# Causal projections first, ScalarE and Pool alone in the split, halves of jobs with maxima between, and ends of the heads by a matmul

## Chip, cores and metric

One Trainium2 chip, all 8 cores, each with its own share of one problem. The metric is the device time in microseconds of the slowest core. Three runs of the kernel before gave a median of 816.97 us (816.54 to 817.37).

## What is computed

x is (4, 2048, 256), 16 heads of 16 channels. Both attentions work on the normalised x, and are added to it:

```python
xn = layernorm(x)
# first: causal, values are xn itself
att = softmax(where(tril, q @ k.T * hd**-0.5, -inf))
y1 = beta * att @ v + alpha * v - gamma * (running mean of v)
# second: two classes of tokens
sim = (qg_n * q_n).sum(-1).mean(-1)
sim = (sim - sim.min()) / (sim.max() - sim.min());  pos = sim > 0.9
# a token attends to the keys of its own class and to the 5 register tokens;
# register tokens get the mean of both classes' results
out = x + y1 + (y2 @ W_proj + b_proj)
```

The similarity takes its smallest and largest value over all tokens of all four batch entries, so each core projects the queries of all 8192 tokens.

## The kernel before

A core owns every second block of 128 queries of one batch entry (TQ = 1024) and all its 2048 keys. Its 16 heads are worked in groups of four, first the four groups of the causal attention (n = 0 to 3), then the four of the class attention (n = 4 to 7).

**Bfloat16 parts.** q and k are projected in float32 and each split into three bfloat16 parts (high, middle, low), so that scores come near float32. A *split job* is one 128x512 projection: TensorE makes four matmuls into a bank (L606), ScalarE copies it to bfloat16 (high, L619), VectorE subtracts (rest, L627), ScalarE copies the rest (middle, L634), Pool subtracts again (low, L641), and SP stores the parts to DRAM (L649, two transfers, 384 KB). There are 24 split jobs, 12 causal and 12 class. The ring of stored parts has `SPLIT_RING` = 4 places, that of the rests 2.

**Operands.** `load(n)` (L496) brings a group's parts back from DRAM with 12 transfers, 2.3 MB, into one of three buffers (`kt`, `qt`). `set_rows(buf)` (L1071) writes a buffer's constant rows with four transfers; it needs the buffer free. Buffers 1 and 2 hold the similarity's tokens at first, and in buffer 2 lay the class rows (`room`).

**Other jobs.** 16 similarity blocks ("x", L589), 8 value jobs ("v", L583), two rounds of dots and norms (L172, L184), and one "mean". After the second norms, `terms` computes the similarity on VectorE; `edges`, `ends`, `classes`, `key_classes` and `query_classes` find smallest and largest values and the rows that mask the classes. `ends` went through a cross-partition reduction on Pool (L1384).

**Maxima.** Ahead of the exp steps of a block of 512 queries, its maxima over the keys are found: an *item* is a pair of matmuls into two of three slots (L1182, on the diagonal also L1191) and two reductions on VectorE (L1439), 832 in all. Then `turn_max` turns them, and SP writes them into `qt` with eight small transfers (L1091).

**Steps.** An exp step is scores (L1247), exp on ScalarE (L1365, with the maxima inside the operands), and the product with the values two steps later (L1279). The third exp step needs all split jobs' rings free, because their room is part of `prob`.

**Order.** `attend_plan` writes one list of events; each engine walks through it in order and waits on semaphores. The main list is fixed (`JOBS`, then exp steps); items are merged into it by a beam search that weighs what is left on TensorE and VectorE, with durations and due times from constants (`EVENT_COST`, `LOADING`, `STORING`; 0.87 us for a similarity block). It knows no DMA queue. Before, jobs came in this order: causal splits 0 to 5, load 0, 8 similarity blocks, dots, a value job, norms, 8 similarity blocks, dots, 7 value jobs (norms after the first, `terms` and `reuse` after the second of them), causal splits with the mean among them, class splits. Until "mean" the jobs use three banks, then four. SP issues all transfers in the order of the list. At the event `reuse` it loads w_p, sets buffer 1's rows and issues load 1; buffer 2's rows are set later, load 2 is issued at the first exp step.

## Time and profile before

| | us |
|---|---|
| median of 3 runs | 816.97 |
| the profiled execution | 818.25 |
| its span (slowest core, 7) | 816.5 |
| TensorE busy | 749.0 |
| VectorE busy | 632.9 |
| ScalarE busy | 463.7 |
| Pool busy | 62.1 |
| first exp step's matmuls | from 239.3 on |

Spans of the eight cores lie between 807.9 and 816.5 us. The page gives one execution on core 7. Busy times are read per engine; an engine's idle time counts only where the next work of the path waits for it. The granted clock is TensorE's, as a share of its full 2.4 GHz. Times in rows are from the span's start.

### The profile page before, as it was taken

The page shows a single profiled execution, that of the slowest core. Times are in us where ns is not written, and L with a number is a line of the kernel's source. Part 1 is how long each engine was busy: PE and PEld are TensorE (multiplying, and loading weights), DVE is VectorE, ACT ScalarE, POOL GpSimd, SP SyncE. Part 2 cuts the span into 40 slices and gives each one's busy share as a digit, 9 for nine tenths or more (in the row PEclk, how much of TensorE's full clock was granted, in tenths as well). Part 3 has the DMA queues.
Part 4 walks back from the last instruction along what each step waited for, and adds up shares of the span by engine and source line. Part 5 has one row for each costly group of instructions (what it writes and reads, how often), then busy time and mean ns, then how long its engine had stood idle before and what let it go on. Part 6 is the DMA issues. An engine that isn't in the chain of part 4 may idle for free.

```text
span 816.5 us, 15651 instructions; the slowest of 8 cores (807.9 to 816.5 us)
## 1 busy us (share of the span) xinstructions
PE 749.0 (92%) x6462; PEld 262.0 (32%) x6462; DVE 632.9 (78%) x1167; ACT 463.7 (57%) x575; POOL 62.1 (8%) x61
## 2 busy tenths in 40 slices
PE   5889979848869999999999999999999999999997
PEld 2346424412323343332332323222322223222333
DVE  3994026784749989899999999999999999999012
ACT  1151312201547766667777676876777667767773
POOL 0561101001520000000000000000000000000000
PEclk9999989857979999999999999999999999999999
DMA  8722731810768061080340700061000000000000
GB/s 259 264 104 37 182 53 30 138 40 20 183 154 116 2 104 16 3 123 1 55 69 2 123 1 2 2 98 25 2 2 2 2 2 2 1 1 1 3 20 33
DMA packets 27168, 46.51 MB, mean 57 GB/s; under 512 B 6392, under 2 KB 17152, under 8 KB 26968
## 3 DMA queue, kind: packets, MB, share of 16 engines
q1 hardware_dynamic: 27096, 45.50, 27.3%
q8 instruction: 51, 0.84, 0.4%
q14 instruction: 21, 0.17, 0.1%
HBM read 32.48 MB, written 10.51 MB: 53 GB/s over the span
## 4 chain that ended last, share of the span: by engine, by line
PE 70%; DVE 10%; ACT 4%; DMA 3%; issue 2%; SPq 1%; POOL 1%; ACTq 0%; DVEq 0%
PE att_o_ps L1279 23%; PE att_score L1247 18%; PE att_slot L1182 14%; DVE att_part_max L1439 7%; ACT prob L1365 3%; PE att_score L606 3%; PE att_score L589 2%; PE att_score L583 2%; DMA ops_qt<-q_parts 1%; PE att_slot L1325 1%; PE att_slot L1315 1%; DVE prob L627 1%; PE att_slot L1191 1%; PE att_slot L1207 1%; DMA k_parts<-prob 1%
## 5 line engine op out<-in xcount | busy, mean ns | idle before, releaser
L1439 DVE TENSOR_REDUCE att_part_max<-att_slot 128x1 f32<-128x512 f32 (+1 forms) x832 | 506.4, 663 | 64.1 <-PE att_slot L1191 36.8
L1365 ACT ACTIVATE prob<-att_score 128x1024 f32<-128x1024 f32 (+1 forms) x452 | 395.5, 929 | 160.0 <-PE att_score L1247 132.9
L1247 PE MATMUL att_score<-ops_qt,ops_kt 60*128 60x512 bf16 (+7 forms) x1792 | 224.7, 357 | 3.1 <-ACTq L633 1.1
L1182 PE MATMUL att_slot<-ops_kt,ops_qt 58*128 58x512 bf16 (+1 forms) x832 | 162.7, 388 | 43.8 <-DVE att_part_max L1439 37.8
L1279 PE MATMUL att_o_ps<-prob,v_f 128*17 128x512 f32 x1024 | 135.1, 598 | 0.0
L1182 PEld LDWEIGHTS att_slot<-ops_kt,ops_qt 58*128 58x128 bf16 x832 | 40.2, 93 | 256.0 <-DVE att_part_max L1439 236.9
L1247 PEld LDWEIGHTS att_score<-ops_qt,ops_kt 60*128 60x128 bf16 (+1 forms) x1792 | 77.1, 95 | 95.9 <-ACT prob L1365 41.2
L1279 PE MATMUL att_o_ps<-prob,v_a 128*17 128x512 f32 (+3 forms) x768 | 80.6, 491 | 0.0
L619 ACT CAST prob<-att_score 128x512 bf16<-128x512 f32 x24 | 14.0, 583 | 60.8 <-PE att_score L606 49.8
L627 DVE TENSOR_TENSOR prob<-att_score,prob 128x512 f32<-128x512 f32 x24 | 16.6, 690 | 34.0 <-ACT prob L619 28.4
L332 PE MATMUL cls_bank<-ops_kt,w_p 128*128 128x512 f32 x64 | 32.8, 670 | 5.6 <-DMA ops_kt<-in_x_t 4.6
L641 POOL TENSOR_TENSOR prob<-prob 128x512 bf16<-128x512 f32 x24 | 27.9, 1165 | 89.6 <-ACT prob L634 82.6
L634 ACT CAST prob<-prob 128x512 bf16<-128x512 f32 x24 | 14.8, 618 | 31.6 <-DVE prob L627 31.6
L589 PE MATMUL att_score<-ops_kt,w_p 128*128 128x512 f32 x64 | 32.4, 646 | 0.1
L606 PE MATMUL att_score<-prob,w_f 128*128 128x512 f32 x48 | 29.1, 744 | 0.0
L1279 PEld LDWEIGHTS att_o_ps<-prob,v_f 128*17 128x17 f32 x1024 | 17.3, 95 | 36.1 <-issue 33.3
L606 PE MATMUL att_score<-prob,w_a 128*128 128x512 f32 x48 | 26.4, 700 | 1.2 <-PEq L228 1.2
L1345 ACT ACTIVATE ops_qt<-att_score 128x512 f32<-128x512 f32 x16 | 9.6, 597 | 28.7 <-PE att_score L589 28.6
L1549 DVE RECIPROCAL att_inv<-att_slot 128x16 f32<-128x16 f32 (+1 forms) x20 | 4.7, 234 | 23.4 <-PE att_slot L1325 21.2
L332 PEld LDWEIGHTS cls_bank<-ops_kt,w_p 128*128 128x128 f32 x64 | 13.3, 214 | 25.0 <-issue 17.1
L1407 POOL TENSOR_TENSOR base<-base,att_y_sb 128x256 f32<-128x256 f32 x8 | 5.8, 726 | 189.9 <-DVE att_y_sb L1550 189.9
L1279 PEld LDWEIGHTS att_o_ps<-prob,v_a 128*17 128x17 f32 x768 | 12.8, 95 | 20.5 <-issue 15.0
(154 smaller groups left out, 440.6 us busy)
## 6 DMA issues: line engine op xcount, KB each, us to landing
ops_kt<-in_x_t SPq DMA_DIRECT2D x16, 512.0 KB, 6.6
k_parts<-prob SPq DMA_DIRECT2D x32, 192.0 KB, 3.1
ops_kt<-k_parts SPq DMA_DIRECT2D x16, 384.0 KB
ops_kt<-k_parts SPq DMA_DIRECT2D x16, 256.0 KB
q_parts<-prob SPq DMA_DIRECT2D x16, 192.0 KB, 3.0
ops_qt<-q_parts SPq DMA_DIRECT2D x16, 192.0 KB
prob<-in_x_own SPq DMA_DIRECT2D x1, 2048.0 KB, 14.1
ops_kt<-k_parts SPq DMA_DIRECT2D x16, 128.0 KB
```

The costliest lines, as they stand in the source:

```text
L332: mm = nc.tensor.matmul(out[:, :], w_c[:, k, m * P:(m + 1) * P], xb[blk][:, k, :], start=(k == 0), stop=(k == KC - 1))
L583: mm = nc.tensor.matmul(out[:, t * C:(t + 1) * C], xn_t[:, k, at:at + P], const["w_f"][:, k, 2 * C:3 * C], start=(k == 0), stop=(k == KC - 1))
L589: mm = nc.tensor.matmul(out, similar["w_c"][:, k, m * P:(m + 1) * P], similar["xb"][blk][:, k, :], start=(k == 0), stop=(k == KC - 1))
L606: mm = nc.tensor.matmul(out, w[:, k, at:at + P], tokens, start=(k == 0), stop=(k == KC - 1))
L627: nc.vector.tensor_tensor(spl["rest"][:, s % REST_RING, :], bank, spl["split"][:, s % SPLIT_RING, high, :], ALU.subtract).then_inc(spl["re ...
L634: nc.scalar.copy(spl["split"][:, s % SPLIT_RING, 1, :], spl["rest"][:, s % REST_RING, :])\
L641: nc.gpsimd.tensor_tensor(spl["split"][:, s % SPLIT_RING, low, :], spl["rest"][:, s % REST_RING, :], spl["split"][:, s % SPLIT_RING, 1, :] ...
L1182: mm = nc.tensor.matmul(slots[:, (k + par) % SLOTS, 0:w], qt[n % BUFS][rows, 2 * a, q0:q0 + P], kt[n % BUFS][rows, 2 * a, kb * QB:kb * QB ...
L1247: mm = nc.tensor.matmul(pair[:, par, lo:QB], kt[n % BUFS][rows, 2 * a + part, j * P:(j + 1) * P], qt[n % BUFS][rows, 2 * a + part, i * QB ...
L1279: mm = nc.tensor.matmul(o_ps[32 * h:32 * h + VW, lo:QB], v[:, j, h0 + h, :], prob[:, s % PRING, h, lo:QB], start=(j == 0), stop=(s in last ...
L1365: nc.scalar.activation(prob[:, s % PRING, heads, lo:QB], score[:, banks, lo:QB], ACT.Exp, scale=SCALE).then_inc(exp_done, 1)
L1439: nc.vector.tensor_reduce(maxima[:, par, a, t, kb:kb + 1], slots[:, (k + par) % SLOTS, 0:w], AX.X, ALU.max).then_inc(slot_used, 1)
```

## The change

- **Order of jobs.** All 12 causal splits come first; load 0 stays behind the sixth. Then similarity blocks with the first three value jobs, two class splits, the mean, five class splits and five value jobs in turn, five class splits. `terms` and `reuse` follow the second norms at once.
- **Split.** From the seventh split (`DIRECT` = 6) VectorE takes no part: ScalarE copies the bank in float32 (`whole`, two places) and in bfloat16, which frees the bank; Pool subtracts twice, and the middle, low and store of a split come one split later in each engine's order. After the last job `flush` ends the last split.
- **Halves.** Split and value jobs are two events, `begin` and `job`, each two of four matmuls, so that an item can come between. `ITEMS_FROM` goes: items may start as soon as load 0 is due.
- **Operands.** A load's first half (part 0, eight transfers plus masks) has a semaphore of its own, for which the items wait; the exp steps wait for the other half too. `reuse` sets rows of buffers 1 and 2, then loads 1. Load 2 is issued after the first class split, when all causal parts are stored. The scratch rows leave buffer 2 for `y_f`, `o_sb` and a new tile.
- **Ends.** The largest values of the 16 rows are put on a diagonal, spread by a matmul with ones (`spread`) and reduced on VectorE, in place of Pool's reduction.
- **Masks** are stored in `flush`; load 4 waits for them.
- **Constants.** The planner's `LOADING` and `STORING` change, and half a job costs 0.865.

```diff
 def load(sp, ops, n, parts, masks):
...
-def loads_before(n):
-
-    return sum(16 * 2 * (6 + 2 * (m // GPB == CLASS)) for m in range(n % BUFS, n + 1, BUFS))
+    for part, loaded in ((0, ops["main_loaded"][buf]), (1, ops["rest_loaded"][buf])):
+        for par in range(2):
+            for which, dst in (("k", kt), ("q", qt)):
+                for run in RUNS[which]:
...
 
-JOBS = (splits_of(CAUSAL)[:FIRST] + similarity_jobs(2) + VALUE_JOBS[:1] + similarity_jobs(3) + VALUE_JOBS[1:]
-        + splits_of(CAUSAL)[FIRST:FIRST + 2] + [("mean",)] + splits_of(CAUSAL)[FIRST + 2:] + splits_of(CLASS))
+def alternating(splits, values):
+    return [job for pair in zip(splits, values) for job in pair]
+
+
+JOBS = (splits_of(CAUSAL) + similarity_jobs(2) + VALUE_JOBS[:1] + similarity_jobs(3) + VALUE_JOBS[1:3]
+        + splits_of(CLASS)[:2] + [("mean",)] + alternating(splits_of(CLASS)[2:7], VALUE_JOBS[3:])
+        + splits_of(CLASS)[7:])
+IN_HALVES = [job[0] in ("k", "q", "v") for job in JOBS]
...
-    nc.scalar.copy(spl["split"][:, s % SPLIT_RING, 1, :], spl["rest"][:, s % REST_RING, :])\
-      .then_inc(spl["mid_made"], 1)
+def split_from_bank(nc, act, spl, s, bank, bank_free):
+
+    x = s - DIRECT
+    if x >= WHOLE_RING:
+        act.wait_ge(spl["rest_pooled"], x - WHOLE_RING + 1)
+    nc.scalar.copy(spl["whole"][:, x % WHOLE_RING, :], bank).then_inc(spl["whole_made"], 1)
+    act.wait_ge(spl["stored"][s % SPLIT_RING], 32 * (s // SPLIT_RING))
+    nc.scalar.copy(split_place(spl, s, 0), bank).then_inc(bank_free, 1)
+
+
+def split_rest_pooled(nc, pool, spl, s, bank_free, turns):
+
+    x = s - DIRECT
+    pool.wait_ge(spl["low_made"], s - REST_RING + 1)
+    pool.wait_ge(spl["whole_made"], x + 1)
+    pool.wait_ge(bank_free, turns)
+    nc.gpsimd.tensor_tensor(spl["rest"][:, s % REST_RING, :], spl["whole"][:, x % WHOLE_RING, :],
+                            split_place(spl, s, 0), ALU.subtract).then_inc(spl["rest_pooled"], 1)
+
+
+def split_mid(nc, act, spl, s):
+    if s < DIRECT:
+        act.wait_ge(spl["rest_made"], s + 1)
+    else:
+        act.wait_ge(spl["rest_pooled"], s - DIRECT + 1)
+    nc.scalar.copy(split_place(spl, s, 1), spl["rest"][:, s % REST_RING, :]).then_inc(spl["mid_made"], 1)
 
 
 def split_low(nc, pool, spl, s):
...
-ITEMS_FROM = 14
-EVENT_COST = {"edges": 2.4, "ends": 1.2, "classes": 1.9, "key_classes": 2.1, "query_classes": 1.4}
+EVENT_COST = {"edges": 2.4, "ends": 1.7, "classes": 1.9, "key_classes": 2.1, "query_classes": 1.4}
 FULL, ROWS_TILED, COLS_TILED = 0, 1, 2
 SWITCH, DRAIN, RELEASE = 0.105, 0.17, 0.05
-LOADING, TURNING, STORING = 12.0, 7.5, 2.3
+LOADING, TURNING, STORING = 9.0, 7.5, 3.1
...
     stream.append(("turn_max", turn))
 
-    after = {SPLITS[FIRST - 1]: ["load"], ("x", 11, 1): ["dots2"], VALUE_JOBS[0]: ["norms2"], ("x", 15, 1): ["dots3"],
-             VALUE_JOBS[1]: ["norms3"], VALUE_JOBS[2]: ["terms", "reuse"], ("mean",): ["edges"],
-             SPLITS[FIRST + 2]: ["ends"], SPLITS[FIRST + 3]: ["classes"], SPLITS[FIRST + 4]: ["key_classes"],
-             SPLITS[FIRST + 5]: ["query_classes"]}
+    after = {SPLITS[FIRST - 1]: [("load", 0)], ("x", 11, 1): [("dots2",)], VALUE_JOBS[0]: [("norms2",)],
+             ("x", 15, 1): [("dots3",)], VALUE_JOBS[1]: [("norms3",), ("terms",), ("reuse",)],
+             SPLITS[CAUSAL_SPLITS]: [("load", 2)], ("mean",): [("edges",)], SPLITS[CAUSAL_SPLITS + 3]: [("ends",)],
+             SPLITS[CAUSAL_SPLITS + 4]: [("spread",)], SPLITS[CAUSAL_SPLITS + 5]: [("classes",)],
+             SPLITS[CAUSAL_SPLITS + 6]: [("key_classes",)], SPLITS[CAUSAL_SPLITS + 7]: [("query_classes",)],
...
     main = []
     for job in range(len(JOBS)):
+        if IN_HALVES[job]:
+            main.append(("begin", job))
...
-                        set_rows(2)
+                    if job in SPLIT_NUMBER and SPLIT_NUMBER[job] != DIRECT:
+                        store_parts(sp, spl, SPLIT_NUMBER[job] - (SPLIT_NUMBER[job] > DIRECT), parts)
+                elif event[0] == "flush":
+                    store_parts(sp, spl, len(SPLITS) - 1, parts)
+
...
 
                     sp.wait_ge(dots_done, 2)
                     sp.wait_ge(norms_done, 2)
                     sp.dma_start(const["w_p"][:, :, :], ins["w_proj"]).then_inc(w_p_in, 16)
                     set_rows(1)
-                    sp.wait_ge(ops_set, 16 * 8)
+                    set_rows(2)
+                    sp.wait_ge(ops_set, 16 * 12)
                     load(sp, ops, 1, parts, masks)
                 elif event[0] == "load":
 
-                    wait_stored(sp, spl, FIRST)
-                    sp.wait_ge(ops_set, 16 * 4)
-                    load(sp, ops, 0, parts, masks)
+                    wait_stored(sp, spl, FIRST if event[1] == 0 else CAUSAL_SPLITS)
+                    if event[1] == 0:
...
 
-                        sp.wait_ge(ops_set, 16 * 4 * BUFS)
...
                     if first:
-                        pe.wait_ge(loaded[n % BUFS], loads_before(n))
+                        pe.wait_ge(main_loaded[n % BUFS], main_loads(n))
...
                             pe.wait_ge(rows_in, ROWS_DMA * main)
+                            if i == 0:
+                                pe.wait_ge(rest_loaded[n % BUFS], rest_loads(n))
...
+                elif kind in ("begin", "job"):
                     x = event[1]
+                    if kind == "job" and IN_HALVES[x]:
+                        project_tokens(nc, const, xn_t, similar, JOBS[x], score[:, JOB_BANKS[x], :], 1)\
+                          .then_inc(job_made, 1)
+                        continue
...
+                          .then_inc(job_made, 1)
+                elif kind == "spread":
+                    pe.wait_ge(ends_apart, 2)
+                    nc.tensor.matmul(slots[:, event[1] % SLOTS, 0:2 * H], const["ones"][0:H, :],
+                                     apart[:, :, :].rearrange("p e h -> p (e h)"), start=True, stop=True)\
+                      .then_inc(slot_made, 1)
...
                     if JOBS[x] in SPLIT_NUMBER:
-                        split_high(nc, act, spl, SPLIT_NUMBER[JOBS[x]], bank)
-                        split_mid(nc, act, spl, SPLIT_NUMBER[JOBS[x]], job_free[JOB_BANKS[x]])
+                        s = SPLIT_NUMBER[JOBS[x]]
+                        if s < DIRECT:
+                            if s >= SPLIT_RING:
+                                act.wait_ge(spl["stored"][s % SPLIT_RING], 32 * (s // SPLIT_RING))
+                            split_high(nc, act, spl, s, bank)
+                            act.wait_ge(spl["rest_made"], s + 1)
+                            act.sem_inc(job_free[JOB_BANKS[x]], 1)
+                            split_mid(nc, act, spl, s)
+                        else:
+                            split_from_bank(nc, act, spl, s, bank, job_free[JOB_BANKS[x]])
+                            if s > DIRECT:
+                                split_mid(nc, act, spl, s - 1)
...
-                    pool.wait_ge(ends_made, 1)
-                    nc.gpsimd.partition_all_reduce(both[:, :], ends[:, :], P, bass.bass_isa.ReduceOp.max)\
-                      .then_inc(ends_shared, 1)
+                    x = event[1]
+                    if JOBS[x] in SPLIT_NUMBER:
+                        s = SPLIT_NUMBER[JOBS[x]]
+                        if s < DIRECT:
+                            split_low(nc, pool, spl, s)
+                        else:
+                            split_rest_pooled(nc, pool, spl, s, job_free[JOB_BANKS[x]], JOB_TURNS[x] + 1)
+                            if s > DIRECT:
+                                split_low(nc, pool, spl, s - 1)
...
                 elif kind == "ends":
-                    dve.wait_ge(ends_set, 1)
-                    nc.vector.tensor_reduce(ends[0:H, :], edge, AX.X, ALU.max).then_inc(ends_made, 1)
+                    chain.link(nc.vector.tensor_reduce(ends[:, :], edge, AX.X, ALU.max))
+                    for e in range(2):
+                        nc.vector.tensor_scalar(apart[:, e, :], shape_const(const, "ident")[0:H, 0:H],
+                                                ends[:, e:e + 1], None, ALU.mult).then_inc(ends_apart, 1)
+                elif kind == "spread":
+                    nc.vector.tensor_reduce(both[:, :], slots[:, k % SLOTS, 0:2 * H]
+                                            .rearrange("p (e h) -> p e h", e=2), AX.X, ALU.max).then_inc(slot_used, 1)
+                    dve.wait_ge(slot_used, k + 1)
```

## Rows read from the trace of the kernel before

**Rows 1.** The page, busy time, share of the span, instructions of each engine.

```profile
PE 749.0 (92%) x6462; PEld 262.0 (32%) x6462; DVE 632.9 (78%) x1167; ACT 463.7 (57%) x575; POOL 62.1 (8%) x61
```

**Rows 2.** Windows by stage: busy us (count) of each engine, granted clock, DMA share, GB/s.

```profile
150.00:182.30 32.30, 18.87 (x76) 5.33 (x76) 26.24 (x43) 2.57 (x5) 2.31 (x2) 0.65 0.53 89
182.30:239.30 57.00, 43.15 (x121) 15.82 (x119) 31.27 (x62) 18.01 (x31) 17.92 (x16) 0.83 0.45 111
239.30:294.00 54.70, 54.30 (x602) 20.17 (x606) 48.55 (x94) 39.75 (x53) 2.88 (x3) 0.95 0.40 63
...
578.00:667.00 89.00, 87.26 (x886) 25.22 (x884) 85.22 (x152) 63.66 (x68) 0.00 (x0) 1.00 0.01 2
```

**Rows 3.** The same for the maxima's line L1439: VectorE busy (count), clock, DMA share, GB/s.

```profile
111.00:239.30 128.30, 54.52 (x95) 0.82 0.40 83
...
757.00:816.50 59.50, 0.00 (x0) 0.97 0.06 19
```

**Rows 4.** Waits of TensorE, 240 to 757 us: us, times, longest.

```profile
PE att_slot L1182 <- DVE att_part_max L1439: 10.5, 26, 0.8
```

**Rows 5.** The chain that ended last, 108 to 262 us: start, length, what.

```profile
111.27 3.71 PE att_score L589 x4
...
115.64 1.91 PE att_score L589 x4
117.55 0.32 PE att_slot L1182 x2
```

**Rows 6.** Timeline of VectorE: start, busy, line, count, idle before and what ended it.

```profile
111.31 0.76 DVE L1439 TENSOR_REDUCE att_part_max<-att_slot 128x1 f32<-128x256 f32 x2 [23.44 <-PE att_slot L1191]
...
117.91 1.29 DVE L1439 TENSOR_REDUCE att_part_max<-att_slot 128x1 f32<-128x512 f32 x2 [0.94 <-PE att_slot L1182]
...
141.31 3.34 DVE L191 RECIPROCAL att_y_sb<-att_y_sb 128x512 f32<-128x512 f32 x1
...
148.19 0.48 DVE L1468 MEMSET att_o_ps<- 128x512 f32 x1 [0.18 <-DVE sim_term L193]
...
195.65 0.16 DVE L1480 TENSOR_TENSOR att_width<-att_both 128x1 f32<-128x1 f32 x1 [5.18 <-POOL att_both L1384]
```

**Rows 7.** Groups by line, the passes of a split: busy, mean ns of one.

```profile
L627 DVE TENSOR_TENSOR prob<-att_score,prob 128x512 f32<-128x512 f32 x24 | 16.6, 690 | 34.0 <-ACT prob L619 28.4 <-POOL prob L641 3.3 <-issue 2.0
...
L641 POOL TENSOR_TENSOR prob<-prob 128x512 bf16<-128x512 f32 x24 | 27.9, 1165 | 89.6 <-ACT prob L634 82.6 <-issue 7.0
```

**Rows 8.** Timelines, 87 to 111 us, of SP, ScalarE, TensorE; the DMA share.

```profile
87.98 0.62 ACT L634 CAST prob<-prob 128x512 bf16<-128x512 f32 x1 [0.84 <-DVE prob L627]
...
93.36 1.29 SPq L505 DMA_DIRECT2D ops_kt<-k_parts  x3
...
110.67 0.40 PE L1182 MATMUL att_slot<-ops_kt,ops_qt 58*128 58x256 bf16 x2 [4.59 <-DMA ops_qt<-q_parts]
109.00:111.00 2.00, 0.33 (x6) 0.28 (x6) 0.00 (x0) 0.00 (x0) 0.00 (x0) 0.50 0.12 17
```

**Rows 9.** Landing of the qr transfers (by tile), and of the output's stores (DMA issues).

```profile
DMA to landing us min/median/max: 8.2/10.1/12.5
out<-base SPq DMA_DIRECT2D x8, 128.0 KB, 1.9
```

**Rows 10.** Timelines of SP and ScalarE around the two later row sets.

```profile
138.01 0.65 SPq L1077 DMA_DIRECT2D ops_kt<-y_f  x1
...
147.40 1.24 SPq L505 DMA_DIRECT2D ops_kt<-k_parts  x3
...
218.75 0.64 SPq L1077 DMA_DIRECT2D ops_kt<-y_f  x1
...
223.50 3.33 SPq L649 DMA_DIRECT2D q_parts<-prob  x2
226.88 5.07 SPq L1091 DMA_DIRECT2D ops_qt<-att_turned  x8
229.24 0.59 ACT L619 CAST prob<-att_score 128x512 bf16<-128x512 f32 x1 [4.56 <-DMA q_parts<-prob]
```

More of the change, by code:

```diff
@@ L597, in project_tokens @@
         return mm
-    which, half, m, tb = job
-    w = const["w_a" if half == CAUSAL else "w_f"]
+    which, kind, m, tb = job
+    w = const["w_a" if kind == CAUSAL else "w_f"]
     at = C * (which == "k") + m * P
-    for k in range(KC):
+    for k in halves:
         if which == "k":
@@ L838, in put_main @@
         kind = event[0]
-        if kind == "job":
+        if kind == "begin":
+            pace.emit(*event)
+            pace.matmuls(FULL, 0.865, pace.banks[JOB_BANKS[event[1]]])
+        elif kind == "job":
             put_job(pace, event[1])
```

174 lines of the change are left out of this document (96 added, 78 removed).

## Prediction

> **What bounds the kernel now.** I read the page's busy shares first, then the busy time by stage, then the waits inside the stages. TensorE is busy 92% of 816.5 us, VectorE 78% [rows 1]; the average hides two regimes. From the first exp step at 239.3 us on, TensorE is 98 to 99% busy in the stretches shown, beside a VectorE at 89 to 96% [rows 2] until 757 us, where no maximum is left [rows 3]; there TensorE waits only 10.5 us for VectorE in all [rows 4]. Before that the main loop's entrance is slow: from 150 to 239.3 us TensorE is busy 62 of 89.3 us, at a granted clock of 0.65 and 0.83 [rows 2], and at the lower of its two levels, 1.2 GHz, the same four matmuls take 3.71 us instead of 1.91 [rows 5]. The change touches almost only what lies ahead of 239.3 us. Behind it the same matmuls stay. So I predict the start of the first exp step and how many maxima are done by then. Before, these are 239.3 us and 95 reductions, 48 pairs [rows 3].
>
> **Prices.** A similarity block costs TensorE 1.91 us at full clock [rows 5]; so does a split projection, which has the same four matmuls, and value, dots and norms jobs, which move as many columns, cost the same. A pair of maxima costs TensorE 0.32 us [rows 5], a little more with a diagonal, and VectorE 1.29 us at 512 columns and 0.76 at 256 [rows 6]. A pass of a split costs VectorE 0.69 and Pool 1.165 us [rows 7], ScalarE 0.62 us [rows 8].
>
> **Removed.** 18 subtractions leave VectorE: 18 x 0.69 = 12.4 us [rows 7]. With them goes its in-order waiting for ScalarE's high copy. The cross-partition reduction on Pool, for which VectorE waits 5.18 us [rows 6], becomes one tiny matmul and a reduction, 0.5 to 1 us. Halving a job adds no matmul; it lets a pair of maxima in every 0.96 us. Half a job plus a pair is 0.96 + 0.33 = 1.29 us of TensorE against 0.85 to 1.38 us of VectorE: both nearly full. Before, a whole job lay between pairs, and VectorE had some 0.95 us free ahead of each pair [rows 6].
>
> **Added.** ScalarE gets a third pass per split, 18 x 0.6 = 11 us. It was busy 18.0 of 57 us [rows 2], so that is covered. Pool gets 18 x 1.165 = 21 us more and then needs 2.33 us a split. Twelve class splits take it 28 us; with value jobs and maxima between, TensorE needs 1.91 + 2 x 0.33 = 2.57 us a job, so Pool is hidden but for the last splits (0 to 3 us). The Trainium skill's GPSIMD Engine Reference, under "Key points", says that VectorE is structurally about twice as fast for elementwise work; here the ratio is 1.165/0.69 = 1.7, the row decides. By the page's factor the Pool would need 2.8 us a split, and the last splits would cost some 3 us more.
>
> **What is moved, and past which queue.** This carries the forecast. All stores, operand loads and row sets are issued by SP, in event order. A load is 12 transfers of 2.3 MB: issued from 93.36 to some 99.2 us (the first three in 1.29), and TensorE, which waits for it, goes on at 110.67, 17.2 us after the first issue [rows 8]; the data itself is through by 109.2 (a DMA share of 0.12 from 109 to 111 us), 14.8 us or 155 GB/s. What is issued behind a load lands behind it: the twelve small qr transfers (4 to 12 KB) behind load 2 took 8.2 to 12.5 us, where a 128 KB store into an idle queue takes 1.9 us [rows 9]. And the q store behind the row set of 218.75 to 223.5 us made ScalarE wait 4.56 us [rows 10]. The Trainium skill's DMA: Bandwidth & Descriptors, under "Queues, rings and completion order", says that each engine consumes its ring in order, though a later transfer may complete its write first; the qr row agrees with the first half.
>
> Before, load 0 is followed by similarity blocks, which store nothing. Afterwards causal splits 6 to 11 follow at once, and the ring holds four. Splits 6 to 9 pass; split 10 waits for the store of split 6, which SP issues behind load 0. Store 6 is issued at about 99.3 and lands at 109.2 + 2.5 (384 KB at 155 GB/s) + 1 = 112.8 (bounds 103, if it overtakes, to 114). ScalarE ends split 5's middle copy at 88.6 (87.98 + 0.62) [rows 8]; split 6's two copies end at 89.9 and free job 9's bank; jobs 9 to 12 take 4 x 1.91 us, and TensorE stops at 97.6 us. Job 13 needs split 10's bank, free after a high copy at 113.5. The planner opens the first maxima only after jobs 15 or so, as it charges 0.87 us for a similarity block, and knows no queue. So TensorE idles 16 us here, against the 4.6 us before [rows 8], and the maxima start at 119, not 111.3.
>
> From 113.5 there are 21 units until the second norms: 21 x 1.91 = 40.1, some 18 pairs x 0.33 = 6, slow clock 2 (as behind 110.67 [rows 5]): the event "reuse" comes at R = 161.6 us. Before it was at 137.6, just ahead of the first row set.
>
> At R, SP now sets two buffers' rows. One set took 138.0 to 147.4 us [rows 10]; the second adds 7.4 us (its 9.4 less 2 of latency): load 1 is issued at R + 17 and lands at R + 34 (main half from R + 26 on). Store 11 is issued behind it and lands at R + 36. Load 2 waits for that store, and lands at R + 53. The store of class split 12 is behind load 2: R + 54.8 = 216.4 us. Class split 16 needs that slot of the ring. The TensorE work free of it: v2, two splits, mean (not before `terms`, 7.4 us of VectorE, as from 141.31 to 148.7 us [rows 6]), then six jobs of 2.57 us up to 188 us; the next one waits for the bank of split 15, whose high copy waits for store 11 (197); after two jobs the banks are full again until 217. ScalarE, in order, holds the value copies behind the blocked high copy; SP holds nothing that could come earlier. These two stalls, 9 and 14 us, take back what the halves win.
>
> After 217.0: one job at slow clock, 4.2 us, and six of 2.57 us: 236.6; then a high copy, 0.6: the first exp step can start at 237.3 us, 2.0 us earlier than before. Pairs done: 18 by R, 12 to 188, 4 to 203, 14 to the end, less one for the class steps: 47 (bounds 40 to 55), against 48. A missing pair costs TensorE 0.4 us: +0.4 us. If the main loop is paced by VectorE it costs 1.38 us.
>
> **Sum.** The profiled run took 818.25 us, 816.5 of it span, and 1.28 above the median 816.97. 816.5 - 2.0 + 0.4 = 814.9 us of span, 816.65 with the 1.75 around it, 815.4 at the median's level. The flush behind the last job ends with a store at some 242 us, ahead of the third exp step that needs it (four exps and 4 us later than the first); uncovered it costs 0 to 3 us. The masks' five transfers are waited for by SP ahead of load 4 and by ScalarE at the second output copy, both some 20 us away. Nothing in the main loop is credited: the loads of groups 3 on hang on the same exp steps, and VectorE's lead at the start is the same.
>
> **Rivals.** (a) The stores do not wait, or the waits fall where the order has other work. Without the queue, job 13 starts at 103, R is 152, no stall follows, and 44 us of alternating halves end at 208: 31 us earlier, about 786 us. For it: VectorE's free time and the granted clock of 0.65. Against it: the qr and the q store rows. If one of the two jams alone holds, 10 to 15 us of this come true: about 802. (b) Slower: VectorE paces the main loop, and the later first maxima (119 against 111) and the stalls, in which nothing runs because every queue is in order, leave only 40 pairs done: 8 x 1.38 = 11 us, less 2.0 at the start: about 826. For it: VectorE at 96% from 578 to 667 us with TensorE at 98% [rows 2] and TensorE's 10.5 us of waits are VectorE's [rows 4]. It decides from about 47 pairs downward. The eight row transfers of a block's maxima (226.88 to 231.95 us [rows 10]) falling between class stores can add 5 us. (c) The change does what it says, but the Pool is the pace: 2.33 us x 18 would show as ScalarE waiting for Pool; with 47 us in 130 it cannot add over 5 us.
>
> **Chances.** The worked sum with its bounds (808 to 823): 0.45. (a) in full, 0.12; in part, 0.23. (b) 0.17, (c) 0.03. A difference under 0.2%, 1.6 us, can't be told from no change here. The sum's own range gives a third faster, a third same, a third slower; with (a) on one side and (b) and (c) on the other: faster 0.50, same 0.15, slower 0.35. Eight in ten: from 790 (most of (a)) to 827 (b).
>
> **What would show it.** A gap of TensorE of some 15 us from 97.6 us with ScalarE waiting for a DMA of k_parts proves the first jam; its absence proves (a). SP's second row set some 17 us ahead of load 1, and a ScalarE wait of over 10 us for a q or k store ahead of the fifth class split prove the second. The first exp step at 237 us and 94 reductions done prove the sum; a first exp step before 225 us refutes it. (b) shows as more than 10.5 us of TensorE waiting for VectorE between the first exp step and the last maximum. VectorE must show no subtraction in the class splits, and no wait for Pool. My order of events beyond job 12 is reasoned from the planner's rules, not seen; if it puts maxima ahead of job 13, they start at 103, half of load 0, and 8 us come back.

## The result and the profile after

The changed kernel takes 834.61 us (median of 4 runs, 833.38 to 836.84) where the kernel before took 817.01 beside it: a ratio of 1.0221 (95% interval 1.0202 to 1.0239). It is slower, and outside the predicted range. The profiled execution spans 833.4 us on core 4, 16.9 more than before. In some executions of most of these kernels some cores show a granted clock of about 0.81 over 100 us or more and take 10 us or more longer; below, times and the *core median* (median span of the cores without such a stretch: 829.5 us for this kernel, 811 to 812 for the one before) leave them out.

The page's busy line, which answers to [rows 1]: VectorE has 16 us less, Pool 20 more, and the span is longer all the same.

```profile
PE 747.8 (90%) x6464; PEld 259.7 (31%) x6464; DVE 616.8 (74%) x1152; ACT 471.9 (57%) x593; POOL 82.3 (10%) x77
```

Windows by stage, columns as in [rows 2], with the new first exp step (233.8 us) as a bound:

```profile
150.00:182.30 32.30, 28.11 (x122) 12.52 (x120) 21.90 (x31) 8.90 (x16) 9.74 (x10) 0.95 0.53 83
182.30:233.80 51.50, 32.03 (x105) 12.71 (x105) 23.11 (x43) 15.45 (x30) 18.16 (x17) 0.80 0.72 153
233.80:294.00 60.20, 54.90 (x586) 19.59 (x586) 48.41 (x95) 39.10 (x52) 5.11 (x5) 0.91 0.10 23
578.00:667.00 89.00, 86.18 (x872) 24.86 (x870) 85.12 (x153) 63.08 (x68) 0.00 (x0) 1.00 0.01 2
```

TensorE stands 19.5 of 51.5 us ahead of the exp steps, and 5 of the first 60 behind them, where it stood 0.4 of 54.7 before [rows 2].

The same for the maxima's line, now L1531, which answers to [rows 3]:

```profile
111.00:160.30 49.30, 21.81 (x38) 0.96 0.07 19
160.30:194.60 34.30, 5.91 (x10) 0.88 0.81 134
194.60:211.90 17.30, 2.58 (x4) 0.70 0.98 198
211.90:233.80 21.90, 14.05 (x24) 0.88 0.44 114
...
233.80:771.00 537.20, 462.03 (x757) 0.98 0.15 27
771.00:833.40 62.40, 0.00 (x0) 1.00 0.05 19
```

And the kernel before over the same last part (L1439):

```profile
239.30:753.00 513.70, 451.86 (x738) 0.99 0.20 32
```

On the slowest core of each trace, the exp steps start 5.5 us earlier, but 76 reductions (38 pairs) are done by then instead of 95 (48). The last maximum ends at 771.0 instead of 753.0; what follows it is 62.4 us, before 63.5. All of the loss lies between: 537.2 us against 513.7.

Timelines of SP, ScalarE and TensorE, 92 to 234 us (start, busy, idle before and what ended it):

```profile
92.44 0.83 SPq L507 DMA_DIRECT2D ops_kt<-k_parts  x2
...
98.02 16.34 SPq L687 DMA_DIRECT2D k_parts<-prob  x8
110.08 0.58 ACT L656 CAST prob<-att_score 128x512 bf16<-128x512 f32 x1 [15.73 <-DMA k_parts<-prob]
110.71 9.10 PE L607 MATMUL att_score<-ops_kt,w_p 128*128 128x512 f32 x16 [14.37 <-ACT prob L656]
...
160.25 0.36 SPq L1180 DMA_DIRECT2D w_p<-in_w_proj  x1
...
176.62 0.78 SPq L507 DMA_DIRECT2D ops_kt<-k_parts  x2
...
182.18 1.29 SPq L687 DMA_DIRECT2D q_parts<-prob  x2
193.98 0.78 SPq L507 DMA_DIRECT2D ops_kt<-k_parts  x2
...
199.80 15.70 SPq L687 DMA_DIRECT2D k_parts<-prob  x8
193.93 0.59 ACT L656 CAST prob<-att_score 128x512 bf16<-128x512 f32 x1 [14.66 <-DMA q_parts<-prob]
211.23 0.58 ACT L656 CAST prob<-att_score 128x512 bf16<-128x512 f32 x1 [15.23 <-DMA k_parts<-prob]
194.56 3.78 PE L624 MATMUL att_score<-prob,w_f 128*128 128x512 f32 x4 [8.85 <-ACT prob L656]
211.87 3.78 PE L624 MATMUL att_score<-prob,w_f 128*128 128x512 f32 x4 [9.84 <-ACT prob L656]
```

Each of the three loads (92.4, 176.6, 194.0) is followed in SP's queue by a store; the high copy that needs the store's place in the ring waits some 15 us, and TensorE behind it 14.4, 8.9 and 9.8. These are the predicted jams.

Waits of TensorE from the first exp step to the last maximum, which answer to [rows 4]:

```profile
PE att_slot L1241 <- DVE att_part_max L1531: 16.1, 29, 0.8
PE att_score L1308 <- DMA ops_qt<-att_turned: 6.4, 3, 2.7
```

And the timelines of SP, TensorE and ScalarE there:

```profile
241.62 8.64 SPq L1207 DMA_DIRECT2D ops_qr<-q_parts  x12
250.31 18.20 SPq L1149 DMA_DIRECT2D ops_qt<-att_turned  x16
...
293.03 0.80 SPq L507 DMA_DIRECT2D ops_kt<-k_parts  x2
...
300.59 4.90 SPq L1149 DMA_DIRECT2D ops_qt<-att_turned  x8
256.50 1.05 PE L1308 MATMUL att_score<-ops_qt,ops_kt 60*128 60x512 bf16 x8 [2.71 <-DMA ops_qt<-att_turned]
312.81 1.05 PE L1308 MATMUL att_score<-ops_qt,ops_kt 60*128 60x512 bf16 x8 [1.58 <-DMA ops_qt<-att_turned]
465.18 1.94 ACT L1451 ACTIVATE prob<-att_score 128x1024 f32<-128x1024 f32 x2 [7.90 <-PE att_score L1308]
```

With fewer pairs done ahead, a block's maxima end later, and its turned rows are issued behind the qr transfers (250.3) and behind load 3 (300.6); TensorE waits for them. At 465 us ScalarE has stood 7.9 us: from 456.5 on, TensorE's list holds almost nothing but maxima, and six times it waits 0.2 to 0.8 us for VectorE. The prediction's sign of rival (b), more than 10.5 us of TensorE waiting for VectorE, is there: 16.1 us.

### The profile page after: what moved, and what is told of

It reads as the page before. It is cut to its first block, busy times and chain, and to the rows that moved or that the text cites. A ratio compares the mean times of both kernels' runs of the same rounds, so it can differ in the third digit from the quotient of the medians.

```text
span 833.4 us, 15661 instructions; the slowest of 8 cores (826.7 to 833.4 us)
## 1 busy us (share of the span) xinstructions
PE 747.8 (90%) x6464; PEld 259.7 (31%) x6464; DVE 616.8 (74%) x1152; ACT 471.9 (57%) x593; POOL 82.3 (10%) x77
## 4 chain that ended last, share of the span: by engine, by line
PE 66%; DMA 7%; DVE 7%; SPq 5%; ACT 3%; issue 2%; POOL 0%; ACTq 0%; POOLq 0%
PE att_o_ps L1340 21%; PE att_score L1308 18%; PE att_slot L1241 13%; DVE att_part_max L1531 6%; PE att_score L607 4%; DMA k_parts<-prob 3%; ACT prob L1451 2%; PE att_score L624 2%; DMA ops_qt<-att_turned 2%; SPq L507 2%; DMA q_parts<-prob 2%; SPq L1149 1%; SPq L1135 1%; PE att_slot L1399 1%; PE att_slot L1389 1%
## 5 line engine op out<-in xcount | busy, mean ns | idle before, releaser
L1531 DVE TENSOR_REDUCE att_part_max<-att_slot 128x1 f32<-128x512 f32 (+1 forms) x832 | 506.4, 663 | 117.2 <-PE att_slot L1241 57.3
L1308 PE MATMUL att_score<-ops_qt,ops_kt 60*128 60x512 bf16 (+7 forms) x1792 | 227.5, 361 | 9.4 <-DMA ops_qt<-att_turned 6.4
L1241 PE MATMUL att_slot<-ops_kt,ops_qt 58*128 58x512 bf16 (+1 forms) x832 | 160.5, 382 | 19.4 <-DVE att_part_max L1531 17.1
L1340 PE MATMUL att_o_ps<-prob,v_a 128*17 128x512 f32 (+3 forms) x768 | 82.3, 502 | 0.0
L607 PE MATMUL att_score<-ops_kt,w_p 128*128 128x512 f32 x64 | 32.4, 642 | 14.4 <-ACT prob L656 14.4
L656 ACT CAST prob<-att_score 128x512 bf16<-128x512 f32 x18 | 10.7, 592 | 45.7 <-DMA k_parts<-prob 31.0
L665 POOL TENSOR_TENSOR prob<-spl_whole,prob 128x512 f32<-128x512 f32 x18 | 21.4, 1191 | 65.1 <-ACT prob L656 64.7
L624 PE MATMUL att_score<-prob,w_a 128*128 128x512 f32 x48 | 22.9, 636 | 1.7 <-PEq L228 1.2
L607 PEld LDWEIGHTS att_score<-ops_kt,w_p 128*128 128x128 f32 x64 | 12.0, 202 | 28.3 <-ACT prob L656 15.2
L654 ACT COPY spl_whole<-att_score 128x512 f32<-128x512 f32 x18 | 10.6, 587 | 17.6 <-PE att_score L624 17.4
## 6 DMA issues: line engine op xcount, KB each, us to landing
ops_qt<-q_parts SPq DMA_DIRECT2D x16, 192.0 KB, 10.5
```

The lines of the kernel that those rows point to most:

```text
L607: mm = nc.tensor.matmul(out, similar["w_c"][:, k, m * P:(m + 1) * P], similar["xb"][blk][:, k, :], start=(k == 0), stop=(k == KC - 1))
L624: mm = nc.tensor.matmul(out, w[:, k, at:at + P], tokens, start=(k == 0), stop=(k == KC - 1))
L656: nc.scalar.copy(split_place(spl, s, 0), bank).then_inc(bank_free, 1)
L665: nc.gpsimd.tensor_tensor(spl["rest"][:, s % REST_RING, :], spl["whole"][:, x % WHOLE_RING, :], split_place(spl, s, 0), ALU.subtract).then ...
L1241: mm = nc.tensor.matmul(slots[:, (k + par) % SLOTS, 0:w], qt[n % BUFS][rows, 2 * a, q0:q0 + P], kt[n % BUFS][rows, 2 * a, kb * QB:kb * QB ...
L1308: mm = nc.tensor.matmul(pair[:, par, lo:QB], kt[n % BUFS][rows, 2 * a + part, j * P:(j + 1) * P], qt[n % BUFS][rows, 2 * a + part, i * QB ...
```

## Experiments

Sixteen kernels, each from the changed one unless named otherwise. First exp step, reductions left at it, end of the last maximum and time behind it are medians over the cores of the profiled execution that have no stretch at 0.81 (for three_undone over all eight); the core median is over all runs, with the number of cores that it counts. Cores differ by up to 10 us within one execution, so only medians are compared here. Lines in fences are of one core: the slowest, but core 2 of load0_behind and pairs48, core 0 of load2_late and core 4 of rows_pool.

| kernel | first exp step | left | last maximum | us each | behind it | core median (cores) |
|---|---|---|---|---|---|---|
| before | 237.3 | 738 | 751.0 | 0.696 | 62.1 | 811-812 |
| changed | 232.0 | 757 | 767.6 | 0.707 | 62.1 | 829.5 (32 of 32) |
| load0_behind | 225.7 | 757 | 761.1 | 0.708 | 61.8 | 824.6 (26 of 40) |
| load2_late | 218.4 | 757 | 760.2 | 0.715 | 62.0 | 822.1 (8 of 32) |
| rows_pool | 230.5 | 757 | 772.2 | 0.714 | 62.1 | 833.2 (24 of 40) |
| pairs48 | 243.1 | 738 | 757.5 | 0.697 | 62.0 | 820.3 (22 of 32) |
| three_undone | 232.6 | 738 | 759.6 | 0.714 | 62.1 | 802.7 (16 of 72) |
| stores_pool | 205.3 | 754 | 744.9 | 0.716 | 61.9 | 807.4 (32 of 40) |
| stores_pool_paced | 229.7 | 726 | 737.8 | 0.700 | 71.6 | 810.7 (78 of 96) |
| queue_known | 270.4 | 673 | 744.6 | 0.705 | 92.5 | |
| old_order | 208.3 | 746 | 731.6 | 0.700 | 61.9 | 793.6 (38 of 48) |
| old_stores_pool | 210.7 | 746 | 737.5 | 0.707 | 62.0 | 800.0 (34 of 40) |
| old_no_halves | 202.9 | 770 | 742.7 | 0.700 | 62.0 | 806.0 (64 of 64) |
| old_dve | 206.8 | 766 | 741.4 | 0.698 | 62.0 | 804.0 (72 of 80) |
| old_allreduce | 212.0 | 744 | 737.3 | 0.707 | 62.2 | 799.0 (28 of 32) |
| old_load2_late | 195.1 | 747 | 716.8 | 0.698 | 62.1 | 779.2 (32 of 32) |
| old_pairs48 | 211.3 | 738 | 726.1 | 0.697 | 62.9 | 788.4 (32 of 32) |
| old_both | 200.3 | 738 | 714.6 | 0.697 | 63.7 | 777.7 (24 of 32) |

From the first exp step on every one of them takes 0.70 to 0.72 us for each reduction left. After the last, those with up to 48 pairs done at the step take 62 to 64 us.

**load0_behind**, **load2_late**: one load moved past the stores that it held up.

```diff
- elif event[0] == "load":
+ elif event[0] == "load" and event[1] == 2:
...
+ if job == SPLITS[CAUSAL_SPLITS - 1]:
+     wait_stored(sp, spl, FIRST)
+     load(sp, ops, 0, parts, masks)
```

> SP alone is changed: it issues load 0 behind the store of split 10 and not behind that of split 5; the order of events on the other engines is that of the changed kernel. Theory (queue): the gap of 14.4 us from 96.3 us goes; the first maxima, behind the fifth similarity block, then wait for load 0, whose main half lands at about 112 us, some 5.5 us of waiting; the second norms come about 8 us earlier and all that follows too: 825 to 828 us against 834.6. Rival (the maxima's pace alone sets the end, the gap hides behind them): the first maximum moves from 120 to 112 us, so nearly the same number by another way; told apart by the first exp step, which stays at 234 us under the rival only if something else bounds it. Rival (the gap is not the queue's): the wait for k_parts stays and the time is 834.

Load 0 is issued behind split 10's store. 833.4 and 831.1 us, core median 824.6 (changed: 829.5). The step comes 6 us earlier, and 5 to 6 come through to the end. The jam of 14.4 us is gone, but TensorE now waits 9.2 us for load 0 itself; the theory had the mechanism and hoped for 8 us.

```diff
- SPLITS[CAUSAL_SPLITS]: [("load", 2)], ("mean",): [("edges",)],
+ ("mean",): [("edges",)],
...
  if event[1] == 0:
+     load(sp, ops, 2, parts, masks)
```

> Load 2 is issued at the first exp step, as in the kernel before, and not behind the first class split; the order of events is otherwise the same. Theory (queue): the third gap (9.8 us, ScalarE waiting 15.2 us for k_parts from 196 us) goes with 2 us of slow clock, the second (8.9 us, behind load 1) stays; the rows of the second block of maxima now lie behind load 2 in the queue and the fourth block of exps waits some 6 us for them instead of 2.7: in all 825 to 830 us. Rival: loads do not hold up what is behind them in the ring, only SP's own waiting does: then the gap shortens to SP's issue time of 5.8 us and the rows are not late, 820 us.

Core median 822.1, from 8 cores: 7.4 us saved, of 13.6 us at the step, as the theory had it. Load 2 now stands ahead of the qr transfers and the second block's rows, for which TensorE waits 8.9 us once.

**stores_pool**: the stores of splits 6 to 23 leave SP's queue.

```diff
  split_low(nc, pool, spl, s - 1)
+ store_parts(pool, spl, s - 1, parts)
```

> The stores of splits 6 to 23 are issued by Pool, right behind its low part, and not by SP behind the loads; order of events unchanged. Theory (queue): all three gaps of the entrance go, 14.4, 8.9 and 9.8 us, and some 4 us of slow clock behind them: the first exp step comes at about 197 us, and the end at 795 to 800 us, if the main loop keeps its length of 599.6 us. Rival (VectorE paces the main loop): only 39 pairs lie ahead of the first exp step in any case, so the length of the main loop stays and the number is the same; it would be longer if maxima are the limit from the first exp step on: up to 815. Rival (issue on Pool is slow): Pool needs more than 2.6 us a split and becomes the pace of the twelve class splits; 820 or more, with ScalarE waiting for Pool.

812.0 and 814.1 us. The jams go (TensorE's gaps):

```profile
102.83 3.78 PE L608 MATMUL att_score<-ops_kt,w_p 128*128 128x512 f32 x4 [5.85 <-ACT prob L657]
110.30 7.54 PE L608 MATMUL att_score<-ops_kt,w_p 128*128 128x512 f32 x12 [3.69 <-ACT prob L657]
```

and the DMA issues from 90 to 115 us (KB each, median us to landing) show that a store no longer queues behind the whole load, though it shares the engines with it:

```profile
k_parts<-prob POOLq DMA_DIRECT2D x8, 192.0 KB, 7.9
ops_kt<-k_parts SPq DMA_DIRECT2D x2, 384.0 KB, 10.3
```

So SP's ring was the cause of the jams. The Trainium skill's DMA: Bandwidth & Descriptors, under "Queues, rings and completion order", says that a DMA engine takes turns between the queues that it has work for; these rows agree. But of the 26.7 us won at the step, 22.7 reach the last maximum: only one pair more is done by then, and each reduction left takes 0.716 us instead of 0.707. The rival's bound (up to 815) holds, the theory's 795 to 800 doesn't.

**rows_pool**: the turned rows issued by Pool instead of SP.

```diff
- sp.dma_start(qt[n % BUFS][at:at + 1, 2 * a, i * QB:(i + 1) * QB],
+ pool.dma_start(qt[n % BUFS][at:at + 1, 2 * a, i * QB:(i + 1) * QB],
```

> The small transfers that write the turned maxima into the operands are issued by Pool and not by SP, so that they neither wait for SP's other issues nor lie behind a load in SP's ring. Entrance unchanged. Theory (queue in the main loop too): TensorE's waits for the turned rows at 256, 311 and 424 us (2.7, 1.6 and 2.1 us) go, and the slow clock behind them: 826 to 829 us. Rival (the main loop is longer because fewer maxima lie ahead of each block, VectorE being the pace): the waits move to VectorE, 832 to 835 us.

Core median 833.2, 4 us slower: TensorE still waits 6.4 us for the rows, 3 times. Pool's timeline shows that the edit did not free them:

```profile
246.25 1.04 POOL L1490 COPY ops_qr_exp<-ops_qr 128x1024 bf16<-128x1024 bf16 x1 [14.78 <-DMA ops_qr<-q_parts]
247.23 4.11 POOL L1476 DMA_DIRECT2D ops_qt<-att_turned  x8
```

VectorE turns the first rows at 236.1 us, but Pool, in its own order, first waits for the qr transfers and issues the rows 11 us later. In the changed kernel the first rows are turned at 241.8 and issued by SP at 250.3, behind the qr transfers: that wait is the queue's. The other two blocks' rows are issued 0.3 us after they are turned (300.3 and 409.8), each right behind a load; whether late making or the load ahead makes TensorE wait there, this run can't tell.

**pairs48**: 48 pairs instead of 39 ahead of the first exp step.

```diff
+ if s == 0 and a == 0 and sum(e[0] == "item" for e in stream[:pace.items]) < 48:
+     return False
```

> Edit: the planner may not place the first exponential step before 48 pairs of maxima are placed (the changed kernel has 39); nothing else. Of the nine pairs that this adds, four land beside the class half's splits and five or six behind the last one. Theory A (what costs is the count of pairs at the first exponential step, because VectorE paces the main loop: 513.7 us for its last 737 reductions before the change, 537.1 us for 756 after, 0.70 us each): the first exponential step comes about 7 us later, at 241, nine pairs fewer are left (19 reductions, 13 us), the 8 us in which ScalarE stands at 457 to 465 is gone, and some of the waits for turned rows with it, 820 to 827. Theory B (the count is beside the point, the main loop is long for another reason): the 7 us are added, 838 to 842.

823.7 us, core median 820.3. The step comes 11 us later and the last maximum 10 us earlier. Windows of its maxima's line, and TensorE's waits over the same stretch:

```profile
248.00:763.00 515.00, 452.16 (x739) 1.00 0.15 26
PE att_slot L1243 <- DVE att_part_max L1533: 11.9, 29, 0.8
```

That is the kernel before's 513.7 us for 738: with the pairs back, the main loop is the old one, the waits for turned rows are gone and so is the stop at 465 us. Theory A holds, though the step came 11 us later and not 7.

**stores_pool_paced** and **queue_known**: the planner counts SP's queue, as here for the turned rows and so for loads, qr transfers and stores, and 1.9 us for a similarity block; with the stores on Pool it puts 53 pairs ahead of the step, with the stores on SP 81.

```diff
- pace.rows = {**pace.rows, u: read + TURNING}
+ pace.queue = max(pace.queue, read) + 5.5
+ pace.rows = {**pace.rows, u: pace.queue + 2.0}
```

> Edit: the stores of splits 6 to 23 issued by Pool behind the low part (as in stores_pool, 812 to 814), and a planner that knows what a similarity block really takes (1.9 us), that SP's queue holds a load, the class offsets and the turned rows one behind the other, and that a store takes 4.5 us; it then puts 53 pairs ahead of the first exponential step instead of 39. Theory A (two causes, both needed: stores behind loads in SP's ring, and too few pairs ahead of the main loop): first exponential step 206 + 14 pairs of 0.6 to 1.2 us = 215 to 222, then 726 reductions of 0.70 us and 5 us of waits for rows, last maximum at 728 to 735, 790 to 798. Theory B (TensorE has no slack left once the jams are gone, so that pairs only move): 808 to 815, as stores_pool.

> Edit: stores stay on SP; only the planner learns that stores queue behind loads in SP's ring and that a load holds the ring 15 us, so that it fills the stalls with maxima: 81 pairs ahead of the first exponential step. The jams themselves stay. Theory A (the stalls are harmless if VectorE works in them; VectorE was idle 62 of the 124 us between 110 and 233.8): the first exponential step at 240 to 250, 670 reductions left (467 us), so that VectorE is no longer the pace and TensorE is; by TensorE's 577 us of before less 33 pairs of about 0.5 us, 800 to 812. Theory B (what counts is when the exponential steps start, not what VectorE has done by then): 840 and more.

Theory A misses in both, and the numbers are theory B's. stores_pool_paced: 814.0 to 820.1 us, core median 810.7. Beside stores_pool, the 14 pairs cost 24 us ahead of the step and save 32 from there to the last maximum, but behind it the kernel now takes 72 us instead of 62: TensorE has work left over. queue_known: 849.7 to 851.0; on the core shown the step comes at 273.3 us, and just ahead of it:

```profile
0.00:272.00 272.00, 93.06 (x158) 0.82 0.52 118
```

158 reductions are done, but in a stall the in-order queues run out of pairs too (14.2 us before 229.2), and the clock is 0.82. From the step to the end its core 3 (266.9 to 834.1) takes 567 us, where the kernel before takes 577: 33 more pairs save 10 us, 0.3 each, about what a pair costs TensorE [rows 5]. That past 48 pairs TensorE bounds the main loop is argued from this; the planner was changed in both kernels too.

**old_order**: the jobs in the order of before; splits, halves and ends stay changed.

```diff
+ JOBS = (splits_of(CAUSAL)[:FIRST] + similarity_jobs(2) + VALUE_JOBS[:1] + similarity_jobs(3)
+         + VALUE_JOBS[1:] + splits_of(CAUSAL)[FIRST:FIRST + 2] + [("mean",)]
+         + splits_of(CAUSAL)[FIRST + 2:] + splits_of(CLASS))
```

> Edit: the order of the jobs is put back (six causal splits, all similarity blocks and value projections, then the other six causal splits and the class half's); the splits by ScalarE and Pool, the halves and the ends by a matmul stay. The planner then puts 43 pairs ahead of the first exponential step. Theory A (the order makes the jams, its gain was the 5.5 us, and the pairs make the loss): no stall of 14 us at the first load, first exponential step near 238, five pairs fewer than before the change (7 us) and one row transfer behind a load: 820 to 828. Theory B (it is the order alone that loses): 812 to 817. Theory C (the splits without VectorE lose by themselves, since Pool's two passes of 1.17 us pace a split where one did before): first exponential step at 245 or later, 830 and more.

797.5 to 798.3 us, a ratio to before of 0.9767 (0.9750 to 0.9785): all three theories were too slow. The order costs 36 us of core median (829.5 less 793.6), the rest of the change gains 18. Windows:

```profile
80.00:110.00 30.00, 29.02 (x104) 11.82 (x103) 2.37 (x5) 10.16 (x18) 3.47 (x3) 1.00 0.75 155
110.00:150.00 40.00, 37.40 (x193) 17.96 (x191) 31.75 (x55) 9.76 (x17) 3.78 (x6) 1.00 0.41 64
150.00:181.00 31.00, 29.56 (x97) 9.99 (x96) 28.04 (x44) 13.21 (x25) 20.13 (x18) 1.00 0.77 156
181.00:194.00 13.00, 0.00 (x0) 0.00 (x0) 1.67 (x5) 0.52 (x2) 0.00 (x0) 0.57 1.05 203
194.00:210.00 16.00, 13.30 (x41) 4.28 (x41) 9.79 (x18) 11.13 (x23) 15.29 (x14) 0.81 0.51 137
```

Load 0 passes beside similarity blocks, TensorE is 95% busy at full clock to 181 us, and VectorE 90% from 150 on. One jam is left, and it is load 2's:

```profile
194.12 3.78 PE L623 MATMUL att_score<-prob,w_f 128*128 128x512 f32 x4 [13.16 <-ACT prob L655]
```

**old_stores_pool**: old_order with the edit of stores_pool.

> Edit: old_order (798) with the stores of splits 6 to 23 issued by Pool. In old_order one stall is left: load 2 holds SP's ring at 175.9 to 181.4, the store behind it lands at about 193, and TensorE stands 13.2 us before 194.1. Theory A (SP's ring is the cause of that stall too): the stall is gone, the first exponential step comes 8 to 12 us earlier than 210, and since VectorE has fewer idle stretches then, 3 to 6 us of it are lost again in the main loop: 786 to 792. Theory B (VectorE paces it all, and what is won ahead of the main loop with the same 43 pairs is lost in it, as 27 us became 20 in stores_pool): 795 to 800.

803.0 to 806.1 us: worse by 6, beyond both theories. Issuing costs Pool some 1.3 us a split on top of its 2.3, and ScalarE waits 14.6 us for Pool and still 16.8 for stores; the step comes 2 us later, and another 4 us are lost behind it, which stays open.

**old_no_halves**: old_order with whole jobs.

```diff
- IN_HALVES = [job[0] in ("k", "q", "v") for job in JOBS]
+ IN_HALVES = [False for job in JOBS]
```

> Edit: old_order with every job whole again, so that a pair of maxima can't stand between two halves of a projection; the planner then puts 31 pairs ahead of the first exponential step instead of 43. Theory A (the halves are what lets VectorE work beside the projections): 12 pairs fewer of 1.38 us each cost up to 17 us, less what TensorE saves ahead of the main loop, 805 to 812. Theory B (the halves bring nothing, since TensorE's order inside a projection is free of VectorE anyway): 796 to 800.

808.7 to 817.8 us (median 811.7). The step comes 5 us earlier without the halves, but 24 reductions fewer are done: 24 x 0.70 = 17 us more behind it, and the last maximum is 11 us later. The halves are worth 12 us. Theory A holds.

**old_dve**: old_order with VectorE subtracting in all splits.

```diff
- DIRECT = FIRST
+ DIRECT = len(splits_of(CAUSAL)) + len(splits_of(CLASS))
```

> Edit: old_order with VectorE subtracting the high part in all 24 splits, from the bank, as before the change; Pool makes only the low part. 34 pairs ahead of the first exponential step. Theory A (freeing VectorE is where the 19 us of old_order come from): 18 subtractions of 0.69 us back on VectorE and nine pairs fewer (12 us), less some of Pool's time: 808 to 816, near the kernel before. Theory B (the order of before was held by the all-reduce and by whole projections, and who subtracts is beside the point): 794 to 802.

807.1 to 812.3 us: the step 1.5 us earlier, 20 reductions fewer (14 us), 10 us in the end. Core median and most times lie between the two theories.

**old_allreduce**: old_order with the ends by Pool.

```diff
+ nc.gpsimd.partition_all_reduce(both[:, :], ends[:, :], P, bass.bass_isa.ReduceOp.max)\
+   .then_inc(ends_shared, 1)
```

> Edit: old_order with the ends of all heads by Pool's all-reduce over the partitions, as before the change, in place of the matmul. In the trace before, Pool issued nothing from 189.5 to 202.6 but the all-reduce, and a reduction of VectorE's waited 5.2 us for it. Theory A (those 13 us of Pool stand on the path, since Pool now makes two passes of 1.17 us for a split and paces them): 806 to 812. Theory B (they hide in the stall behind load 2, 13 us at 181 to 194): 797 to 800.

802.8 to 805.1 us. Pool does nothing but the all-reduce from 177.6 to 196.7 and the step comes 4 us later. It costs 5 us, between the theories. That the jam behind load 2 hides the rest is argued, not shown.

**old_load2_late**, **old_pairs48**, **old_both**: old_order with the edit of load2_late, of pairs48, of both. **three_undone**: the changed kernel with the edits of load0_behind, load2_late and pairs48.

> Edit: old_order (798) with load 2 at the first exponential step, as before the change, instead of behind split 12. Theory A (load 2 in SP's ring is the 13 us stall at 181 to 194): first exponential step near 200, 5 to 9 us earlier at the end, 789 to 794. Theory B (load 2 only moves the queue to the first exponential step, where it stands ahead of the 12 offset transfers and the turned rows of the second block, for which TensorE waited 8.9 us in load2_late): 797 to 802.

783.1 to 787.7 us (median 785.0), a ratio of 0.9583 (0.9539 to 0.9627): below theory A. The stage that held 13 us of nothing:

```profile
150.00:181.00 31.00, 29.90 (x97) 10.56 (x98) 28.12 (x43) 16.40 (x31) 22.72 (x20) 1.00 0.74 166
181.00:195.50 14.50, 11.37 (x45) 3.52 (x44) 12.65 (x24) 9.44 (x17) 14.03 (x13) 0.88 0.59 156
```

The step comes 13 us earlier and the last maximum 15: all of it reaches the end, as as many pairs are done as before, and VectorE is busy 12.7 of the last 14.5 us ahead of the step.

> Edit: old_order with 48 pairs ahead of the first exponential step instead of 43, the five put behind the last split. In old_order VectorE took 524 us for the 746 reductions from the first exponential step to its last, 0.70 us each, as in the kernel before. Theory A (VectorE paces both stretches where TensorE stands for a free slot, so a pair that is moved past the step costs ahead of it what it saves behind it): 795 to 800, no difference. Theory B (a missing pair costs more than its own 1.4 us, as in pairs48 the last maximum came 8 us earlier for nine pairs although the step came 14 us later): 788 to 793.

790.6 to 793.5 us, core median 5.2 less: theory B but for the last half microsecond. The step comes 3.0 us later, the last maximum 5.5 earlier.

> Edit: the changed kernel with its own order of jobs, but load 0 behind the stores of the causal splits (load0_behind), load 2 at the first exponential step (load2_late) and 48 pairs (pairs48). Theory A (these three are all that the order loses, 36 us against old_order): 798 to 806. Theory B (each of the three measured 8 to 11 us by itself and they are the same microseconds in part, and with the similarity blocks behind all the causal splits TensorE has nothing but them from 110 to 150 while VectorE is short of pairs): 808 to 818.

Its nine runs took 823.7 to 826.2 us, a ratio to before of 1.0082 (1.0054 to 1.0111). On 56 of the 72 cores the granted clock is 0.81 for a long stretch with TensorE busy throughout:

```profile
240.00:340.00 100.00, 98.45 (x955) 32.76 (x953) 82.23 (x155) 61.35 (x81) 3.22 (x4) 0.81 0.31 50
```

The 16 others have a median of 802.7, few beside the rest: 26.8 of the 36 us of the order are these three (4.9 + 7.4 + 9.2 = 21.5 one by one). The other 9 us are left open; in its trace TensorE still stands 9.4 us for load 0 and 8.4 at a store behind load 1.

> Edit: old_order with both that helped it: load 2 at the first exponential step (785.0) and 48 pairs ahead of it (792.4 by itself, 5 to 6 us under old_order). Theory A (the pairs were worth something because VectorE stood in the stall of 13 us behind load 2, which is gone now; VectorE was already busy 9 of 10 us from 170 to 200 in old_load2_late): 783 to 787, no further gain. Theory B (pairs moved ahead of the step are worth 1 us each wherever they stand, through the margin of maxima with which each later block begins): 778 to 781.

781.1 and 783.1 us, core median 777.7 against 779.2: just under theory A. Without a stall the pairs cost ahead of the step (5.2 us) nearly what they save behind it. This is the fastest version, 35 us under the kernel before.

## Why the prediction was wrong

**The jams: right.** Predicted: TensorE stops at 97.6 and goes on at 113.5; measured, from 96.3 to 110.7, behind split 6's store. R 161.6, measured 160.25; load 1 at R + 17, measured R + 16.4; load 2 issued on store 11, predicted R + 36, measured R + 33.7; stalls of 9 and 14 us, measured 8.9 and 9.8. First exp step 237.3, measured 233.8. stores_pool shows that SP's queue made them. The Trainium skill's rule that an engine consumes its ring in order (DMA: Bandwidth & Descriptors, "Queues, rings and completion order"), weighed in the prediction, agrees with the stores behind all three loads.

**The step that failed: the pairs done by the first exp step, 47 predicted, 38 measured.** The stretches were given 18, 12, 4 and 14 less one; they got 19, 5, 2 and 12. Between the second norms and the class splits' values I filled a pair in at every half job; the trace shows 10 reductions in those 34 us. Bounds of 40 to 55 didn't hold it.

**And its price: 0.4 us a pair taken, 1.4 measured.** I read TensorE's 98% beside VectorE's 96% [rows 2] as TensorE's loop. pairs48 shows the other reading: nine pairs moved ahead of the step shorten the main loop by 21 to 22 us, 0.70 us for each reduction and the rest by the waits that went with them. With 53 and 81 pairs TensorE has work left over at the end, so the two bounds seem to cross near 48, where the kernel before stood. The sum, mended: -5.5 at the step, 19 x 0.70 = +13.2, +10.3 for 0.710 instead of 0.696 us a reduction (6.4 us of waits for turned rows lie in it, none before), -1.1 behind the last maximum: +16.9, as measured. The prediction held rows late at +5 for possible, in rival (b), and credited nothing for the margin of pairs at each later block.

**Rivals.** (b) is what happened: 40 pairs and 826 us were its numbers, 38 and 834.6 came. It had a chance of 0.17; with the in-order queues already worked out it should have led. (a)'s step at 208 us came true only with the stores taken off SP (205.3); its end at 786 us didn't, as that kernel took 812 to 814. (c): Pool's two passes don't pace the changed kernel (from 111 to 240 us ScalarE waits 0.8 us for Pool); in old_stores_pool, with issuing added, it waits 14.6.

**Parts.** The stalls were expected to take back what halves, free VectorE and ends win, and did so twice over: in the old order these are worth 12, 10 and 5 us one by one, and 32 together (811.5 less old_load2_late's 779.2; the 5 us beyond the three, and what the two semaphores of a load, the masks' move and the planner's constants do, were not tried alone); load 2's move costs 14 of it there, the order 36. I had worked out each jam and still summed to an earlier end, since the count of pairs was taken as safe.

## To carry to other kernels

Moving jobs past each other moves their transfers too: write the DMA queue's order beside the engine's, and put a load only where no store behind it gates a ring. With two engines near 95%, count what is done at the entrance of the loop as well as when it is entered; here the end came out near first step + 0.70 to 0.72 us x reductions left + 62 us, up to 48 pairs. Undo each part alone before judging a change as a whole: three parts of this one gave 32 us, and two cost 50.

## Not expected of the hardware

A store on a second queue (Pool's) landed in 7.9 us beside a running load, where behind it on SP's it took 12 (98.0 to 110.1), but each issue held Pool some 0.65 us. The granted clock has, beside its drops after TensorE stood still (0.57 from 181 to 194 us in old_order, and 3.78 us for four matmuls behind it), a value of 0.81 that holds for 100 us while TensorE is 98% busy (three_undone, 240 to 340 us). What brings it on was not tried.
